# First projection weights in float32 pieces cast on chip, paced staging, split tables, and token loads on SyncE's queue

### Which function is being tuned?

```python
xn = _layernorm(x, axis=-1)                    # x: 32 x 2048 x 1024, float32
q, k, v = xn @ wq.T, xn @ wk.T, xn @ wv.T      # 16 heads of 64
scores = einsum('bhid,bhjd->bhij', q, k) * D   # D: causal, gamma_h ** (i - j)
y = einsum('bhij,bhjd->bhid', scores, v)
y = group_norm_per_head(y) * gn_w + gn_b       # over positions and the head's 64
ffn = (silu(xn @ (wg/127).T) * (xn @ (wu/127).T)) @ (wd/127).T   # int32 weights, 3072 hidden
out = x + y @ wo.T + ffn
```

### Which lines change?

Projection weights come as twelve float32 pieces of 128 x 2048 (256 columns each) that SP loads into the not yet used buffers of `yt` and `xn`; ScalarE and GpSimd cast them into the ring. GpSimd issues no staging before unit 2 and then spreads the 20 transfers up to unit 15. Three tables of 1024 columns are loaded as 256 and 768. All token loads move from ScalarE's queue to fixed places in SP's order. VectorE evicts the first chunk's transposes, from two banks. Statistics and normalising of the next chunk stand at other places within the units.

```diff
+        piece_at = (0, 1, 2, 3, 4, 5, 1, 2, 3, 4, 5, 1)
+        for j, who in enumerate("aaappappappa"):
+            cast_of[j] = (cast_a if who == "a" else cast_p, "aaappappappa"[:j + 1].count(who))
+        def piece(j):
+            b = piece_at[j]
+            t = yt[:, 4096 * b:4096 * (b + 1)] if b < 4 else xn[:, 4096 * (b - 2):4096 * (b - 1)]
+            return t.bitcast(F32)
...
         def sync_program(e):
+            def raw(j):
+                if j >= 6:
+                    before = max(i for i in range(j) if piece_at[i] == piece_at[j])
+                    e.wait_ge(*cast_of[before])
+                e.dma_start(out=piece(j), in_=dram["wa"][j]).then_inc(raw_in[j], 16)
...
+            for mt in range(4):
+                load_x(("ln", 0), mt)
+            const("mhalf")
+            const("ident")
+            raw(0)
+            raw(1)
+            const_first("dq")
+            raw(2)
+            const_first("dk")
+            const("mask")
+            const("g128")
+            const_first("gm")
+            raw(3)
+            load_x(("ln", 1), 0)
+            raw(4)
+            load_x(("ln", 1), 1)
+            raw(5)
+            load_x(("ln", 1), 2)
+            load_x(("ln", 1), 3)
+            for nm in ("dq", "dk", "gm"):
+                const_rest(nm)
+            for j in range(6, 12):
+                raw(j)
...
+            for i in range(3):
+                store_a(i)
+            for mt in range(4):
+                load_x(("ln", 2), mt)
+            for i in range(3, 6):
+                store_a(i)
             for i in range(6, len(loads)):
+                kind, a, b = loads[i - R] if i >= R else ("", 0, 0)
+                if (kind, b) == ("v", 0):
+                    for mt in range(4):
+                        load_x(("ln", 4 * a + 3), mt)
+                    for mt in range(4):
+                        load_x(("res", 4 * a), mt)
+                if (kind, b) == ("gu", 2) and a % NC4 > 0:
+                    n = f_ln_chunk(a)
+                    for mt in range(4):
+                        load_x(("res", a) if n is None else ("ln", n), mt)
+                if (kind, b) == ("gu", 9) and f_ln_chunk(a) is not None:
+                    for mt in range(4):
+                        load_x(("res", a), mt)
                 ring_load(i)
...
         def gpsimd_program(e):
-            for i in range(3):
-                first(i)
             e.wait_ge(c_in["mhalf"], 16)
-            e.wait_ge(c_in["gm"], 16)
...
-                    if s == 0:
-                        if u < 6:
-                            stage("wgu", "s_gu", 2 * u, staged_gu)
-                            stage("wgu", "s_gu", 2 * u + 1, staged_gu)
...
+                    if s == 0 and u >= 2:
+                        while 14 * staged < 20 * (u - 1):
+                            if staged < 12:
+                                stage("wgu", "s_gu", staged, staged_gu)
...
+                            staged += 1
+                    if s == 0 and u < 3:
+                        cast(3 * u + 3)
...
         def scalar_program(e):
-            load_x(("ln", 0))
-            for i in range(8):
-                evac_x(0, i, 3)
-            load_x(("ln", 1))
+            for j in range(3):
+                cast(j)
...
         def vector_program(e):
-            for nm in ("dq", "dk", "mask", "g128"):
-                e.wait_ge(c_in[nm], 16)
             for mt in range(4):
                 ln_stats(0, mt)
             ln_params(0)
+            for i in range(8):
+                mt, half = divmod(i, 2)
+                e.wait_ge(x_pe, i + 1)
+                e.tensor_copy(
...
+                    pb[3 + i % 2][:].rearrange("p (k t) -> p k t", k=4)).then_inc(x0_ev, 1)
```

More of the change, by code:

```diff
@@ L97, in build_nc @@
     dram["x"] = nc.dram_tensor("x", [BSEQ * NC4, 4, 128, C], F32, kind="ExternalInput").ap()
-    dram["wa"] = nc.dram_tensor("wa", [6, 128, 4096], F32, kind="ExternalInput").ap()
+    dram["wa"] = nc.dram_tensor("wa", [12, 128, 2048], F32, kind="ExternalInput").ap()
     dram["wgu"] = nc.dram_tensor("wgu", [NW, 128, 4096], I32, kind="ExternalInput").ap()
@@ L145, in build_nc @@
         c_in = {nm: sem("c_" + nm) for nm, _, _ in CONSTS}
+        c_rest = {nm: sem("c_rest_" + nm) for nm in ("dq", "dk", "gm")}
         x_in = [sem(f"x_in{i}") for i in range(4)]
@@ L148, in build_nc @@
         ring_in = [sem(f"ring_in{i}") for i in range(R)]
-        first_in = [sem(f"first_in{i}") for i in range(6)]
+        raw_in = [sem(f"raw_in{i}") for i in range(12)]
         a_st = sem("a_st")
@@ L157, in build_nc @@
         g_pe, u_pe, d_pe, dn_pe, gm_pe = (sem(n) for n in ("g_pe", "u_pe", "d_pe", "dn_pe", "gm_pe"))
[L159 to L164, removed]
+        v_ev, t_ev, y_ev, x_ev, g_ev, cast_a = (
+            sem(n) for n in ("v_ev", "t_ev", "y_ev", "x_ev", "g_ev", "cast_a"))
+        q_ev, k_ev, s_ev, st_ev, bn_ev, h_ev, d_ev, ln_v, gn_v, z_ev, x0_ev = (
+            sem(n) for n in ("q_ev", "k_ev", "s_ev", "st_ev", "bn_ev", "h_ev", "d_ev", "ln_v", "gn_v", "z_ev",
+                             "x0_ev"))
+        r_ev, aff, ln_p, gn_p, yap, cast_p = (sem(n) for n in ("r_ev", "aff", "ln_p", "gn_p", "yap", "cast_p"))
         loads = ring_loads()
@@ L169, in build_nc, with piece_to @@
             slot_of[key] = i % R
-            if i < 6:
-                landed[key] = (first_in[i], 16)
-            else:
+            if i >= 6:
                 n_in[i % R] += 16
                 landed[key] = (ring_in[i % R], n_in[i % R])
-        xjob = {key: i for i, key in enumerate(x_jobs())}
+        jobs = x_jobs()
+        xjob = {key: i for i, key in enumerate(jobs)}
+        piece_at = (0, 1, 2, 3, 4, 5, 1, 2, 3, 4, 5, 1)
+        cast_of = {}
+        for j, who in enumerate("aaappappappa"):
[4 more added lines that the diff above has]
+            return t.bitcast(F32)
+        def piece_to(j):
+            hf, part, kind = j // 6, j // 3 % 2, j % 3
+            return ring[3 * hf + kind][:].rearrange("p (k n) -> p k n", k=8)[:, :, 256 * part:256 * part + 256]
         def xn_at(c, kc):
@@ L192, in sync_program, with load_x, const, const_first @@
         def sync_program(e):
-            for nm, _, _ in CONSTS:
-                e.dma_start(out=cst[nm][:], in_=dram[nm]).then_inc(c_in[nm], 16)
+            def load_x(key, mt):
+                kind, n = key
+                i = xjob[key]
+                if i > 0:
+                    before, m = jobs[i - 1]
+                    if before == "ln":
+                        e.wait_ge(aff, 4 * m + mt + 1)
+                    else:
+                        e.wait_ge(out_st[mt], 16 * (m + 1))
+                e.dma_start(out=xt[mt][:], in_=dram["x"][n, mt]).then_inc(x_in[mt], 16)
+            def const(nm):
+                e.dma_start(out=cst[nm][:], in_=dram[nm]).then_inc(c_in[nm], 16)
+            def const_first(nm):
+                e.dma_start(out=cst[nm][:, 0:256], in_=dram[nm][:, 0:256]).then_inc(c_in[nm], 16)
+            def const_rest(nm):
+                e.dma_start(out=cst[nm][:, 256:1024], in_=dram[nm][:, 256:1024]).then_inc(c_rest[nm], 16)
+            def raw(j):
[3 more added lines that the diff above has]
+                e.dma_start(out=piece(j), in_=dram["wa"][j]).then_inc(raw_in[j], 16)
             def wait_released(key):
@@ L233, in ring_load, with store_a @@
                 e.dma_start(out=ring[i % R][:], in_=src).then_inc(ring_in[i % R], 16)
-            for i in range(6):
-                e.wait_ge(first_in[i], 16)
+            def store_a(i):
+                hf, kind = divmod(i, 3)
+                for part in range(2):
+                    e.wait_ge(*cast_of[6 * hf + 3 * part + kind])
                 e.dma_start(out=dram["s_a"][i], in_=ring[i][:]).then_inc(a_st, 16)
-            for i in range(6, len(loads)):
+            for mt in range(4):
+                load_x(("ln", 0), mt)
@@ new lines, in sync_program @@
+            for j in range(6, 12):
+                raw(j)
+            for nm in ("bd64", "gnw", "gnb"):
+                const(nm)
+            for i in range(3):
[4 more added lines that the diff above has]
+                store_a(i)
+            for i in range(6, len(loads)):
+                kind, a, b = loads[i - R] if i >= R else ("", 0, 0)
[11 more added lines that the diff above has]
+                        load_x(("res", a), mt)
@@ L239, in sync_program, with cast @@
                 ring_load(i)
         def gpsimd_program(e):
-            def first(i):
-                e.dma_start(out=ring[i][:].rearrange("p (a n) -> p a n", a=4),
-                            in_=dram["wa"][i].rearrange("p (a n) -> p a n", a=4)).then_inc(first_in[i], 16)
+            def cast(j):
+                e.wait_ge(raw_in[j], 16)
+                e.tensor_copy(piece_to(j), piece(j).rearrange("p (k n) -> p k n", k=8)).then_inc(cast_p, 1)
             def stage(src, dst, i, s):
@@ L266, in state @@
                 gmp = cst["gm"][:, 128 * pr:128 * (pr + 1)]
```

(87 more changed lines are left out.)

### What did one profiled run look like?

The page is one execution under the profiler, slowest core; times in us unless marked ns, Lnnn a source line. Parts: engine busy times, 40 slices in busy tenths (PEclk is TensorE's granted clock), DMA queues, the critical chain, the costliest instruction groups (busy, mean ns, idle before and its releaser), DMA issues.

```text
span 3342.5 us, 49116 instructions; the slowest of 8 cores (3297.8 to 3342.5 us)
## 1 busy us (share of the span) xinstructions
PE 3140.6 (94%) x18440; PEld 1588.8 (48%) x18440; DVE 1018.8 (30%) x1964; ACT 525.7 (16%) x897; POOL 423.9 (13%) x562
## 2 busy tenths in 40 slices
PE   3477999999999999989999999999999999999998
PEld 2244544444456644434446654444445664444443
DVE  1344512121236631212216651212123663111110
ACT  1122211110202220201112221011021222010010
POOL 1122130000002230000001213000000223000000
PEclk9788999999999999999999999999999999999999
DMA  8995345455540144654542034545553014545451
GB/s 191 142 129 89 140 151 189 177 189 187 203 152 2 60 144 166 205 183 177 202 176 77 2 127 152 189 176 202 198 205 139 1 64 152 171 182 201 151 202 63
DMA packets 80674, 493.57 MB, mean 148 GB/s; under 512 B 9792, under 2 KB 10048, under 8 KB 35008
## 3 DMA queue, kind: packets, MB, share of 16 engines
q1 hardware_dynamic: 50976, 362.49, 30.8%
q0 software_dynamic: 11040, 60.82, 9.2%
q10 hardware_dynamic: 18432, 67.12, 5.6%
HBM read 477.81 MB, written 60.82 MB: 161 GB/s over the span
## 4 chain that ended last, share of the span: by engine, by line
PE 86%; DMA 8%; DVE 2%; issue 1%; another core or an unknown queue 1%; POOL 1%; ACT 0%; ACTq 0%; SPq 0%; DVEq 0%; POOLq 0%
PE pb L782 36%; PE pb L838 26%; PE pb L634 12%; PE pb L625 6%; DMA out<-sb_xt 4%; DMA sb_xt<-x 3%; PE pb L652 1%; PE pb L684 1%; PE pb L614 1%; DMA sb_g<-g 1%; PE pb L643 1%; PE pb L679 1%; PE pb L662 1%; DVE sb_st L435 1%
## 5 line engine op out<-in xcount | busy, mean ns | idle before, releaser
L782 PE MATMUL pb<-sb_xn,sb_ring 128*128 128x512 bf16 x6144 | 1355.6, 381 | 29.5 <-ACT sb_silu L410 29.5
L782 PEld LDWEIGHTS pb<-sb_xn,sb_ring 128*128 128x128 bf16 x6144 | 599.0, 98 | 744.6 <-issue 48.7
L838 PE MATMUL pb<-sb_ring,sb_ha 128*128 128x512 bf16 x3072 | 668.3, 379 | 0.0
L538 DVE SCALAR_TENSOR_TENSOR sb_ha<-pb,sb_silu 128x512 bf16<-128x512 f32 x384 | 265.6, 692 | 1027.5 <-PE pb L782 952.0
L410 ACT ACTIVATE sb_silu<-pb 128x512 bf16<-128x512 f32 x384 | 228.5, 597 | 1671.2 <-PE pb L782 1582.2
L634 PE MATMUL pb<-sb_xn,sb_ring 128*128 128x512 bf16 x2048 | 482.9, 384 | 0.5 <-issue 0.5
L838 PEld LDWEIGHTS pb<-sb_ring,sb_ha 128*128 128x128 bf16 x3072 | 300.6, 98 | 362.4
L566 DVE TENSOR_TENSOR sb_xt<-pb,sb_xt 128x512 f32<-128x512 f32 x128 | 79.4, 682 | 821.4 <-PE pb L838 821.4
L634 PEld LDWEIGHTS pb<-sb_xn,sb_ring 128*128 128x128 bf16 x2048 | 191.1, 98 | 211.0 <-issue 7.0
L625 PE MATMUL pb<-sb_ring,sb_xn 128*128 128x256 bf16 x2048 | 253.0, 278 | 4.5 <-ACT sb_xn L367 4.3
L270 POOL TENSOR_TENSOR sb_rt<-sb_ut,sb_gm 128x384 bf16<-128x384 f32 x128 | 127.7, 998 | 796.2 <-DVE sb_ut L486 790.6
(11 more groups left out here) (50 smaller groups left out, 1224.0 us busy)
## 6 DMA issues: line engine op xcount, KB each, us to landing
sb_ring<-s_gu SPq DMA_DIRECT2D x192, 1024.0 KB, 5.1
sb_ring<-s_wd SPq DMA_DIRECT2D x96, 1024.0 KB, 4.9
sb_xt<-x ACTq DMA_DIRECT2D x128, 512.0 KB, 8.8
sb_ring<-s_wo SPq DMA_DIRECT2D x32, 1024.0 KB, 5.3
out<-sb_xt POOLq DMA_DIRECT2D x64, 512.0 KB, 9.0
sb_ring<-s_a SPq DMA_DIRECT2D x18, 1024.0 KB, 4.8
s_gu<-wgu POOLq DMA_DIRECT2D x12, 1024.0 KB, 27.9
sb_ring<-wa POOLq DMA_DIRECT2D x6, 1024.0 KB, 22.7
```

What stands on the lines that cost most here:

```text
L538: e.scalar_tensor_tensor(ha[:, 512 * fm:512 * (fm + 1)], pb[4 * (i % 2) + (2 * fm + 1) % 3][:], INV127 * INV127, silu[fm % 2][:], ALU.mult ...
L782: m = e.matmul(pb[base + tile % 3][:], wt[:, o:o + 128], xn_at(i, kc), start=kc == 0, stop=kc == 7)
L838: m = e.matmul(pb[bank + mt][:], lhs, wt[:, 512 * k8:512 * (k8 + 1)], start=kc == 0, stop=kc == 31)
```

### How fast was the old version?

| | before |
|---|---|
| median of 3 runs | 3324.03 us |
| profiled execution | 3344.08 us, span 3342.5 us on core 2 |
| cores in it | 3297.8 to 3342.5 us, granted clock 0.979 to 0.984 |
| TensorE busy in the span | 3140.6 us (94%) |
| TensorE busy, 0 to 25 / 25 to 50 / 50 to 75 us | 0.00 / 1.76 / 18.99 us |
| granted clock at 100 to 125 us, 175 to 200 us | 0.50, 0.73 |
| DMA moved, 0 to 25 us | 196 GB/s, engines 84% busy |
| DMA moved, 300 to 325 us / 325 to 350 us | 23 / 1 GB/s |

### What happened to the run time?

Change in run time: -2.9%.

The changed kernel took 3228.14 us (3223.33 us at best) against 3324.03 us before; the ratio is 0.9708, with a 95% interval of 0.968 to 0.9736. Two of four executions of the kernel before, and one of four of the changed one, ran in a slower state, in which cores show a lower granted clock, and stay out of the ratio.

A forecast was written before the change was run, and what follows sets the result against it. DMA was taken to bound the kernel where the change acts; feed-forward would start at 282 us (95 us to unit 3, thirteen units of 13.5 us, 12 us waits), 108 us sooner: 3324 - 108 = 3216, taken as 3220 us, range 3195 to 3265.

The forecast's parts named there:

- the contention of token loads and staging: Start of the kernel: token loads share the DMA engines with the casting queue of weights and staging, 64% of DMA time to 330 us.
- Feed-forward starts at 282 us, 108 us sooner: End of attention: units end at 270 us, plus 12 us of waits; first feed-forward matmul at 282 us instead of 390.
- The estimate: Start of attention: at 196 GB/s, 5.5 MB land by about 30 us (unit 0), 12.6 MB more some 64 us later (unit 3).
- I add 12 us of waits: Attention up to feed-forward: staging and its neighbours still nearly fill the DMA, for which 12 us of waits are added.
- Thirteen units of 13.5 us: Attention from unit 3, near 95 us: thirteen units at the undisturbed 13.5 us each end at 270 us.
- the table that held up the start: Kernel start before the change: nothing starts before a small table, called eighth in a row of tables, lands at 36 us.
- Nothing after that gets shorter: From the feed-forward start to the end: no gain, so the total falls only by the 108 us, 3324 to 3216.
- the other side: Feed-forward: SP's token loads waiting for stores hold weight loads, 9 us in each of 16 chunks, 144 us, 3360; slower over 2%: 0.03.
- Tokens first: Kernel start: the change puts tokens first and staging later, so unit 0 can start at about 30 us.

### Why the total was right and two of its steps were not

**The main cause is when the staging runs, and it is shown.** With two of the 20 staging transfers a unit from the first unit on, and all else as changed, the feed-forward part started at 387.7 us, where it started before the change; held back to the third unit and spread over 14 units, they let that part start at 306.2 us. Put alone into the kernel before, this pacing moved that start to 328.0 us and the time to 3270.09 us (ratio 0.9788). Before, the 20 transfers were all issued by about 289 us, while token loads of 512 KB waited some 35 us for their share of the DMA and VectorE, in order, held up TensorE; after that the DMA lay idle (6% from 300 to 350 us) while the last attention units ran. The pacing uses that idle stretch. In core 2 the pacing alone brought the start of the fourth attention unit (unit 3) from 150 to 116 us, and cut the stretch from there to the feed-forward part from 241 to 214 us. VectorE's waits for token tiles, up to 320 us in the slowest core, were 88.5 us before and are 37.5 us now; they were 91.3 us with the pacing undone and 31.9 us with the pacing alone. The prediction named the contention of token loads and staging, and this was right. No run separates how much comes from holding the staging back and how much from spreading it.

**The total was right:** forecast 3220 us, measured 3228.14 us; forecast -104 us, measured -97 us by the ratio. But this is partly luck, because errors cancelled: 27 us too much were forecast ahead of the feed-forward part, and some 18 us of gain behind it were not forecast at all.

**"Feed-forward starts at 282 us, 108 us sooner" failed:** it starts at 306 us, 81 us sooner. The beginning was even earlier than forecast: unit 0 at 22 us instead of 30, unit 3 at 73 us instead of 95, in the slowest core. The estimate took 196 GB/s; in the first two stretches of 25 us the DMA moved 276 and 331 GB/s. Before the change unit 3 started at 150 us, so nearly the whole gain of the attention lies ahead of it. From unit 3 to the feed-forward part the prediction allowed 13 x 13.5 + 12 = 187 us, but this stretch takes 236 us, hardly less than the 241 us before. Two terms were too small.
- "I add 12 us of waits" for the staging: with 18 of the 20 staging transfers left out the feed-forward started at 279.2 us, so these waits cost 27 us.
- "Thirteen units of 13.5 us": even without that staging, the 13 units took 205 us, 15.8 us each. The 13.5 us were read from the last four units, which do nothing for a next chunk. Four units that also handle the next chunk's tokens took 62.9 and 63.9 us against 54.0 us for the last four. And unit 3 itself stood, 6.7 us in the slowest core of the changed kernel, because ScalarE, which has the last cast, waited for the last weight piece (landed at 81 us); so the casts were not wholly on idle engines.

A small misreading changes nothing in the sum: the table that held up the start is the sixth of the ten in SP's order, not the eighth.

**"Nothing after that gets shorter" failed:** from the first feed-forward matmul to the end, the eight cores took 2917 to 2952 us before and take 2913 to 2916 us now. The output stores free the token buffers, and ScalarE waited for them in its own program before token loads (88.2 us in the slowest core), with silu evictions behind; TensorE stood for 29.5 us there, and for 4.6 to 20.3 us in the other cores. With the token loads of the feed-forward chunks put back on ScalarE alone, both waits returned (81.7 and 22.7 us) and the ratio went from 0.9708 to 0.977, some 21 us. The prediction looked for this wait on the other side: it feared that SP, in order, would hold weight loads behind a token load. That did not happen: SP, eight slabs ahead, waited 38.6 us for output stores in the slowest core, and TensorE waited for no slab in the feed-forward chunks, whereas ScalarE's next silu is what TensorE needs at once. The wait stood in the trace of before, as ScalarE's waits in the feed-forward chunks, and the prediction left it out.

The Trainium skill, in "DMA: Bandwidth & Descriptors", section "Issuing engines are not separate DMA queues", says that transfers from any engine's queue run on the same 16 DMA engines, and that issuing from several only saves the sequencer's time to issue. The first half agrees with this case: a token load on SP's queue took 42.51 us beside the staging on GpSimd's queue, against 9.1 us in the median of the run. The second half is too narrow here, since the choice of the engine was worth some 21 us by what waited behind the load. The same page, section "Anatomy of one DMA — SWDGE (gpsimd) path", says that DMA engines do not wait on semaphores and that the issuing sequencer does. The trace agrees: the 9.87 us ahead of a silu are such a wait.

**"Tokens first" and the float32 pieces brought little.** With all tables loaded whole and ahead of the tokens again, the kernel took 3232.94 us (ratio 0.9681); the first transposes came 9 us later and the feed-forward part 5.6 us. With the projection weights back in the casting queue the ratio was 0.9694; the first transposes came 20 us later and the feed-forward part 6 us. So of an earlier start a good part is given back on the way.

**What stays open:** the pacing alone gives a feed-forward start of 328.0 us and the whole change 306.2 us. Of these 22 us, the start order and the pieces account for about 6 us each when undone singly. In core 2, the rest of the change brings unit 3 another 43 us forward (from 116 to 73 us), but the stretch from there to the feed-forward part grows by 22 us (from 214 to 236 us); which wait takes them back is not shown. Token loads of the attention are also issued sooner now (the second chunk's at 15 instead of 57 us, the third's at 61 instead of 165 us), and VectorE's order changed; neither was undone by itself.

### What carries over to other kernels?

When background transfers and urgent ones share the DMA, hold the background back and spread it over the whole stretch that it may take: an idle DMA right after a starved stretch is the sign. Where an engine that evicts PSUM (the matmul results) issues a load whose buffer is freed by a store, it stands until the store is done, here at a cost of some 21 us; give the load to a queue that runs ahead. And take the length of a repeated unit from units that carry all their side work, not from the last ones.

### What was unexpected of the hardware?

A 512 KB token load lands in 9.1 us in the median of the whole run and held the chain for 42.51 us beside staging at about 1.4 transfers a unit, with the DMA at 1.05 and 0.90 in the profile's count of busy share (150 to 175 and 175 to 200 us). The casting queue took 52.1% of 330 us for its 20 transfers, 0.521 x 330 / 20 = 8.6 us of all 16 engines each, and the profile counts them at the bfloat16 size that they write (20.97 MB, 1.05 MB each): bytes per second beside such transfers understate how busy the DMA is.
